# A hybrid block on one core: the order of gathers, convolution taps and step sizes is changed

## The edit

In each feed-forward pass, three more gathers (16 to 18) are issued before the first scatter, and each later one is issued three scatters earlier. The row addresses `trow` are written before the first two sums of the shared expert are added; the third sum is added within the block loop, in a bank of its own. The last chunk of the shared expert runs at blocks 12 to 15 in place of 1 to 4, and its second product no longer waits for all results. The table load for SiLU comes after the copies of `xT`. In front of the scan, the taps of chunks 2 and 3 come before the folds of the step sizes, the folds and splits alternate, and ScalarE's order follows. GpSimd's operations on chunks 1 to 3 are laid at other groups of the scan.

```diff
-        NB, UB, WR = NQ + NE - 1, 16, 4
+        NB, UB, WR, AHEAD = NQ + NE - 1, 16, 4, 3
+        LAST = 3 * WR
...
+        def sum_bank(c):
+            return bank[(4, 5, 7, 6)[c]]
...
             ln_root(a, ln_set(ln, NCH - 1))
-            table(ACT.Silu)
...
                 nc.scalar.activation(xT[:, cols(c)], bank[XB[c]][:], ACT.Copy).then_inc(f["xt"], 1)
+            table(ACT.Silu)
...
-                if 1 <= n <= NI:
-                    shared(NCH - 1, n - 1)
+                if LAST <= n < LAST + NI:
+                    shared(NCH - 1, n - LAST)
...
             for n in range(UB):
                 gather(n)
+            for n in range(UB, UB + AHEAD):
+                gather(n)
             for n in range(NQ):
                 scatter(n)
-                if n + UB < NQ:
-                    gather(n + UB)
+                if n + UB + AHEAD < NQ:
+                    gather(n + UB + AHEAD)
...
-            add_shared(0)
-            add_shared(1)
             nc.vector.tensor_copy(coef[:, 0, :], cnt[:]).then_inc(f["g"], 1)
...
+            v.wait_ge(f["ic"], (k + 1) * RUN["ic"])
+            nc.vector.tensor_scalar(trow[:], bank[6][:, 0:NQ], -1.0, 0.0, ALU.add, ALU.max).then_inc(f["tr_i"], 1)
+
+            add_shared(0)
+            add_shared(1)
...
-            add_shared(2)
...
             for n in range(NB):
                 result(n)
                 if n + WR - 1 < NB:
                     weights(n + WR - 1)
+                if n == 2 * WR:
+                    add_shared(2)
...
                 if c == NCH - 1:
-                    pe.wait_ge(f["by"], (k + 1) * RUN["by"])
-                elif c >= 2:
-                    pe.wait_ge(f["x"], c - 1 + k * RUN["x"])
+                    pe.wait_ge(f["tr_i"], (k + 1) * RUN["tr_i"])
...
-            pe.wait_ge(f["x"], 3 + k * RUN["x"])
+            pe.wait_ge(f["x"], 2 + k * RUN["x"])
...
-            for c in range(2):
-                for h in range(2):
-                    step_size(c, h)
-                for h in range(2):
-                    step_input(c, h)
+            for h in range(2):
+                step_size(0, h)
+            for h in range(2):
+                step_input(0, h)
+            for h in range(2):
+                step_size(1, h)
             for g in range(NG2):
-                c, q = 2 + (g - 1) // 4, (g - 1) % 4
-                if g and c < NCH:
-                    (step_size if q < 2 else step_input)(c, q % 2)
+                c, m = g // NP + 1, g % NP
+                if c == 1 and m in (1, 3):
+                    step_input(c, m // 2)
+                if 1 < c < NCH and m in (1, 2):
+                    step_size(c, m - 1)
+                if 1 < c < NCH and m in (3, 4):
+                    step_input(c, m - 3)
...
             x_silu(1)
+            x_silu(2)
             dt_relu(0)
-            x_silu(2)
+            x_silu(3)
             dt_relu(1)
-            x_silu(3)
...
             taps(0)
             taps(1)
+            taps(2)
+            taps(3)
             dt_folded(0)
-            taps(2)
             dt_folded(1)
-            taps(3)
             bc_split(0)
+            dt_folded(2)
             bc_split(1)
-            dt_folded(2)
             dt_folded(3)
```

More of the change, by code:

```diff
@@ L561, in add_shared @@
                 v.wait_ge(f["l2"], c + 1 + k * RUN["l2"])
-                nc.vector.tensor_tensor(X[:, chunk(c), :], bank[4 + c % 2][:].rearrange("p (n c) -> p n c", c=C),
+                nc.vector.tensor_tensor(X[:, chunk(c), :], sum_bank(c)[:].rearrange("p (n c) -> p n c", c=C),
                                         X[:, chunk(c), :], ALU.add).then_inc(f["x"], 1)
-            add_shared(0)
-            add_shared(1)
             nc.vector.tensor_copy(coef[:, 0, :], cnt[:]).then_inc(f["g"], 1)
@@ L577, in ffn_vector @@
                                          ALU.is_le))
-            v.wait_ge(f["ic"], (k + 1) * RUN["ic"])
-            nc.vector.tensor_scalar(trow[:], bank[6][:, 0:NQ], -1.0, 0.0, ALU.add, ALU.max).then_inc(f["tr_i"], 1)
             nc.vector.tensor_reduce(ebf[:], past[:], AX_X, ALU.add).then_inc(f["g"], 1)
@@ L676, in shared1 @@
                 for b in bs:
+                    if c == NCH - 1 and b == 1:
+                        pe.wait_ge(f["x"], NCH - 1 + k * RUN["x"])
                     if c == NCH - 1 and b >= 2:
@@ L686, in shared2 @@
                 if c == NCH - 1:
-                    pe.wait_ge(f["by"], (k + 1) * RUN["by"])
-                elif c >= 2:
-                    pe.wait_ge(f["x"], c - 1 + k * RUN["x"])
+                    pe.wait_ge(f["tr_i"], (k + 1) * RUN["tr_i"])
                 for n in range(CT):
                     for b in range(NI):
-                        last = nc.tensor.matmul(bank[4 + c % 2][:, n * C:(n + 1) * C],
+                        last = nc.tensor.matmul(sum_bank(c)[:, n * C:(n + 1) * C],
                                                 hsT[c % 2][:, b, n * P:(n + 1) * P], w2[:, b, :],
@@ L781, in ffn_tensor @@
                 layer2(n)
-                if 1 <= n <= NI:
-                    shared1(NCH - 1, (n - 1,))
+                if LAST <= n < LAST + NI:
+                    shared1(NCH - 1, (n - LAST,))
             shared2(3)
@@ L1411, in _ @@
             dt_relu(2)
+            dt_exp(2)
             dt_relu(3)
-            dt_exp(2)
             dt_exp(3)
@@ L1478, in _ @@
                 c_out(2 * g + 2)
-                if c < NCH - 1 and m in (4, 5):
-                    dtx_out(c + 1, m - 4)
+                if c < NCH - 1 and m in (5, 6):
+                    dtx_out(c + 1, m - 5)
                 decays(g + 1, 2)
@@ L1726, in dt_bc @@
                 last.then_inc(m2_mm, 1)
+            x_in(0)
             pe.wait_ge(ld_a, LOADED_A)
@@ L1738, in _ @@
             last.then_inc(st_tr, 1)
-            x_in(0)
             x_turned(2)
@@ L1757, in b_turned @@
                 return last
-            b_turned(0)
-            b_turned(1)
             dt_bc(2)
@@ L1770, in _ @@
             dt_bc(3)
-            b_turned(2)
-            last = b_turned(3)
+            for c in range(NCH):
+                last = b_turned(c)
             last.then_inc(m3_bt, 1)
@@ L1847, in _ @@
                     project_y(c - 1)
-                if c < NCH - 1 and m in (4, 5):
-                    turn_dtx(c + 1, m - 4)
+                if c < NCH - 1 and m in (5, 6):
+                    turn_dtx(c + 1, m - 5)
                 if more:
```

## The program it belongs to

```python
# layer 1: a state-space scan
xz = xn @ W_in.T;  x_part, z = split(xz)
x_conv = silu(depthwise_conv(x_part, conv_w, conv_b))      # 4 taps
dt = softplus(x_conv @ W_dt.T + b_dt);  Bm = x_conv @ W_B.T;  Cm = x_conv @ W_C.T
def step(h, inp):
    h = h * exp(A * dt_t) + xc_t * B_t * dt_t
    return h, sum(h * C_t)
y = (y + x_conv * D) * silu(z);  x = x + y @ W_out.T       # and residuals
# layers 2 and 4: the same feed-forward layer with 8 experts, two for each row
gates = softmax(relu(xf @ Wr1 + br1) @ Wr2 + br2);  tg, ti = top_k(gates, 2)
out = silu(xf @ Ws1 + bs1) @ Ws2 + bs2                     # shared expert
for e in range(8):
    out = out + weight(tg, ti, e) * (silu(xf @ We1[e] + be1[e]) @ We2[e] + be2[e])
# layer 3: causal attention, 16 heads of 8
```

## Baseline

| | us |
|---|---|
| median of 3 runs | 774.4 (771.52 to 775.38) |
| the profiled execution's own time | 774.61 |
| its span in the profile | 772.8 |
| busy: TensorE (PE) | 659.2 (85%) |
| busy: VectorE (DVE) | 538.8 (70%) |
| busy: ScalarE (ACT) | 484.4 (63%) |
| busy: GpSimd (POOL) | 391.4 (51%) |

### One profiled run, no edit

How to read it: one execution, slowest core, us unless ns; L and a number is a source line. 1 busy time by engine, 2 the same in 40 slices (tenths; PEclk the granted TensorE clock), 3 DMA queues, 4 the chain that set the end, 5 groups by cost and what they waited for, 6 DMA issues and landing times.

```text
span 772.8 us, 14364 instructions
## 1 busy us (share of the span) xinstructions
PE 659.2 (85%) x4481; PEld 459.2 (59%) x4493; DVE 538.8 (70%) x1293; ACT 484.4 (63%) x1217; POOL 391.4 (51%) x388
## 2 busy tenths in 40 slices
PE   4895897997997977989988599999999959899891
PEld 2453443544444424779987376667666636799791
DVE  4585798897997993845544678777767747645455
ACT  4758887795895865247655356766666552376560
POOL 4905799788787882074775121022221001547770
PEclk9996799998999998999999589999999979999996
DMA  7800000000000002011112200000000020111115
GB/s 173 247 1 0 1 0 1 0 1 1 1 0 2 0 1 110 1 49 33 52 53 64 84 1 2 1 2 2 1 2 1 2 83 27 32 35 50 52 50 170
DMA packets 24850, 26.84 MB, mean 35 GB/s; under 512 B 5605, under 2 KB 17434, under 8 KB 24778
## 3 DMA queue, kind: packets, MB, share of 16 engines
q1 hardware_dynamic: 20458, 17.29, 7.5%
q0 software_dynamic: 4320, 8.64, 3.8%
HBM read 16.48 MB, written 9.44 MB: 34 GB/s over the span
## 4 chain that ended last, share of the span: by engine, by line
PE 44%; DVE 15%; DMA 3%; issue 2%; ACT 2%; POOL 1%; DVEq 0%; SPq 0%; POOLq 0%
PE banks L753 8%; PE banks L762 8%; PE banks L1093 7%; PE banks L1126 3%; PE banks L1819 3%; PE banks L1107 3%; PE banks L1098 2%; DMA arena<-results 1%; DVE X L657 1%; PE banks L681 1%; DMA arena<-rows_x,trow 1%; DVE arena L556 1%; DVE conv L1610 1%; DVE st_six L280 1%; PE banks L1114 1%
## 5 line engine op out<-in xcount | busy, mean ns | idle before, releaser
L1308 POOL TENSOR_TENSOR conv<-conv,bcr 128x512 f32<-128x512 f32 x128 | 160.2, 1276 | 31.3 <-DVE conv L1610 29.2
L1610 DVE TENSOR_TENSOR_SCAN conv<-decay,banks 128x512 f32<-128x512 f32 x128 | 149.4, 1202 | 18.3 <-PE banks L1819 8.9
L1819 PE MATMUL banks<-conv,ident 128*128 128x512 f32 x256 | 142.8, 641 | 15.3 <-DVE xnT L1617 10.5
L853 ACT ACTIVATE arena<-banks,ngm 128x128 f32<-128x128 f32 (+1 forms) x256 | 86.6, 422 | 69.4 <-DVE ngm L923 69.4
L449 POOL DMA_INDIRECT arena<-rows_x,trow x64 | 63.6, 993 | 65.1 <-DVE trow L580 46.2
L418 ACT ACTIVATE conv<-banks,arena 128x128 f32<-128x128 f32 x240 | 68.4, 368 | 38.3 <-PE banks L753 37.4
L1434 ACT ACTIVATE decay<-arena,Am 128x510 f32<-128x510 f32 x128 | 84.7, 711 | 0.3 <-DVE Am L1633 0.3
L762 PE MATMUL banks<-we,conv 128*128 (+1 forms) x624 | 84.1, 278 | 0.7 <-ACT conv L418 0.7
L455 POOL DMA_INDIRECT results<-arena,trow x64 | 65.2, 1020 | 36.2 <-DVE arena L610 18.1
L1023 POOL TENSOR_SCALAR arena<-arena,own 128x256 f32<-128x256 f32 x28 | 25.3, 920 | 111.0 <-ACT arena L879 111.0
L762 PEld LDWEIGHTS banks<-we,conv 128*128 128x128 f32 x624 | 77.2, 194 | 1.2 <-ACT conv L418 1.1
(11 more groups left out here) (255 smaller groups left out, 1246.0 us busy)
## 6 DMA issues: line engine op xcount, KB each, us to landing
rows_x<-D SPq DMA_DIRECT2D x16, 256.0 KB, 2.4
arena<-results SPq DMA_DIRECT2D x8, 512.0 KB, 6.9
we<-in_L_ffn_We SPq DMA_DIRECT2D x1, 2048.0 KB
we<-in_L_ffn_We SPq DMA_DIRECT2D x8, 256.0 KB
X<-in_L_attn_a_x SPq DMA_DIRECT2D x4, 256.0 KB, 3.7
arena<-rows_x,trow POOLq DMA_INDIRECT x64, 2.6
results<-arena,trow POOLq DMA_INDIRECT x64, 2.3
out<-X SPq DMA_DIRECT2D x4, 256.0 KB, 2.3
```

The source lines that it names most:

```text
L853: last = nc.scalar.activation(PR[:, t % 2, j, at:at + kw], score_bank(t, j)[:, at:at + kw], ACT.Exp, bias=ngm[:, t % 2, h, qt, w:w + 1])
L1308: nc.gpsimd.tensor_tensor(hst[:, u, :], hst[:, u, :], Csb[:, i % 2, :], ALU.mult).then_inc(m3_hc, 1)
L1610: nc.vector.tensor_tensor_scan(hst[:, u, :], decay[:, u, :, :].rearrange("p b t -> p (b t)"), src[:], 0.0, ALU.mult, ALU.add).then_inc(m3_ ...
L1819: nc.tensor.matmul(bank[4 + h][:], ident[:], hst[:, u, :], start=(m == 0 and u < 2), stop=(m == NP - 1 and u >= 2)).then_inc(m3_ns, 1)
```

## A guess before measuring

The kernel was taken as a chain of stages, the change acting on three, each bound by something else. Gains of 7.0 + 2 x (0.8 + 1.7 + 5.2) = 22.4 us gave 752 us, range 745 to 761, faster 0.95.

## Measured

The kernel now needs 2.7% less time.

The kernel after the change took 752.46 us (median of 4 runs, 750.6 to 756.65) against 773.9 us before in the same comparison; the ratio is 0.9733, with a 95% interval of 0.9685 to 0.9782. The profiled execution after the change took 753.17 us, its span is 751.4 us against 772.8 us.

A forecast was written before the change was run, and what follows sets the result against it.

The forecast's parts named there:

- In front of the scan: Before the scan: all taps in front fill VectorE's idle 6.69 us, last fold and exponential about 6.5 us earlier.
- GpSimd's step operations in the scan: In the scan: chunk 1's step inputs move from its start to its middle; 0 to 2 us gained, 0.5 taken.
- The table load behind the copies: Start of each feed-forward pass: the 1.28 us load is hidden, less reciprocal and bias that then show; 0.8 us.
- Addresses first: Each feed-forward pass: additions of 1.20 us and small operations leave the front of the row addresses; gathers start 1.7 us earlier.
- Gathers ahead: Expert blocks: three early gathers bring the last some 8 us earlier, covering 5.4 us lost; 5.2 us counted per pass.
- The slower case: Scan and blocks: GpSimd, nearly full, sets both, with no gain from the rest; 790 us, chance of slower 0.02.

## Looking back

### Why the prediction was right

The prediction was 752 us (745 to 761), faster with 0.95; 752.46 us was measured. The two stalls were named rightly; of the smaller terms some were too small and some too large, and that they cancel is partly luck. Step by step:

**The main cause.** The kernel is faster because two stalls in its order of work are gone. In each of the two feed-forward passes, GpSimd issues gathers and scatters on one queue, one about every 1.3 us, so a pair takes 2.6 to 2.7 us where an expert block takes 1.90 us; before the change the last gathers fell behind, and the nine blocks up to that of the last gather took 22.51 us, after it 17.11 us. With three early gathers and the later shared expert both put back the kernel took 761.23 us and the block loops 92.0 and 90.8 us, as before (92.2 and 91.8), against 86.3 and 85.5 us after. In front of the scan, VectorE no longer idles 6.69 us; with its and ScalarE's order alone put back the idle time returned (6.62 us) and the kernel took 759.99 us.

**In front of the scan: 6.5 us predicted.** The prediction had all taps of the convolution fill VectorE's idle stretch. Right: the table load of the logarithms came 6.42 us earlier, and 7.0 us later again with VectorE's and ScalarE's order put back. TensorE's new order stayed in that kernel, so it does not make this gain by itself; whether it is needed for it was not tried.

**GpSimd's step operations in the scan: 0 to 2 us, 0.5 taken.** The prediction moved some of these operations to other groups of the scan and gave that little, as GpSimd's total stays the same. The term was too small, since the total is not what counts: with one operation in each of eight groups GpSimd needs 6.14 us a group where the scan's group takes 5.64 us, and groups 2 to 7 of the 32 took 35.8 to 36.4 us in the three kernels with the old placing (before, with it alone put back, and with three other parts put back too) and 33.8 us in the five with the new one. With the old placing alone put back the whole scan was only 0.4 us longer, but groups 24 and 25 ran at a granted clock of 0.91 there (18.1 us) and at 0.82 in the kernel after (19.2 us); at a like clock the placing is worth about 1.6 us by estimate. Of the 2.4 us by which the scan is shorter than before, 2.0 lie in groups 2 to 7 and 0.75 in the first two groups, whose cause stays open; the rest adds up to -0.3, with clock changes of 1.0 and -1.2 in it.

**The table load behind the copies: 0.8 us a pass.** Square root to rows went from 1.82 us (295.90 to 297.72) to 0.74 us in the first pass, and from 1.82 us (629.12 to 630.94) to 0.84 us in the second, so 1.1 and 1.0 us. The Trainium skill, "ScalarE: Activation LUTs", section "What ACT_TABLE_LOAD costs", gives about 1283 ns for the load and about 1380 ns more for a drain. The load took 1.28 us here too, but the next activation stood right behind it (296.22 + 1.28 = 297.50, next start 297.51), so the measurement decides for the smaller cost.

**Addresses first: gathers 1.7 us earlier.** This step was over-sized. The prediction took two additions of 1.20 us and a few small operations from in front of the row addresses. From the copy of the chosen experts' numbers to the addresses the time fell from 16.6 to 15.3 us, by 1.3 us in both passes. The sum counted all of VectorE's work taken from there, but the addresses also need TensorE's products, which come behind products of the shared expert: VectorE waits 0.85 us for them now.

**Gathers ahead: 5.2 us a pass.** The prediction had three early gathers bring the last one some 8 us earlier. The size held: from the third block to the last scatter 81.0 us became 75.5 us, 5.5 us (338.31 to 419.31, and 327.99 to 403.49). The reason was half of it. Early gathers alone, with the shared expert put back, do suffice (block loops 86.9 and 86.8 us), and the last gather was issued 62.1 us behind the addresses where it was 70.2, so 8.1 us earlier, as predicted; but the later shared expert alone, with the gathers put back, also keeps more than half of it (88.5 and 87.9 us), which the prediction did not see. With its pieces moved to blocks 12 to 15, GpSimd's first scatter starts 25.2 us behind the addresses in place of 28.6, while the work ahead of the late blocks stays the same in sum: a lead of 3.5 us, where 5.4 us had been lacking. The Trainium skill says in "DMA: Bandwidth & Descriptors", section "Anatomy of one DMA — SWDGE (gpsimd) path", that a wait for a semaphore is made by the issuing sequencer ahead of dispatch, not by the DMA engines. The traces agree as far as they go: a gather is issued only after the scatter in front of it, and with the gathers put back the chain runs from a block's result at 382.39 us over the scatter that waited for it, issued at 383.05 us, to the gather at 384.37 us.

**The sum.** 22.4 us were predicted, 21.4 us measured. Up to the scan's end 7.0 us were predicted and 8.8 us came (6.4 + 2.4). In the block loops 10.4 us were predicted and 12.2 us came (5.9 + 6.3). For the table load and the addresses 5.0 us were predicted, and the stretches that hold them gave 0.9 us (1.1 - 0.2); 0.5 us went at the end. So the hit within 1.0 us is partly luck: 3.6 us too little in some terms stand against 4.1 us too much in others.

What these stretches lack goes in good part with a lower clock. In the first pass, from the normed rows to the copy of the chosen numbers took 13.67 us against 12.83, at a granted clock of 0.75 against 0.87. At the start of attention the full clock came back 35.6 us behind the last scatter, before the change after 31.1 us. The stretch from there to the second pass's addresses took 243.1 us in this trace, but 240.5 to 240.7 us in the four kernels with the same code there in which the clock was back after 29.9 to 31.6 us, about 2.4 us less than the 243.0 us of before; it took 243.0 and 244.7 us in the two where it was back after 35.6 and 39.6 us.

**The slower case.** The prediction's case for slower was GpSimd setting the pace in scan and blocks. In the blocks GpSimd does issue almost without a break, but its last scatters wait for the last blocks again; in the scan it was the old placing that went over GpSimd's limit. The price of the case was added up wrongly: 2 x 3 x 1.3 + 10 x 1.25 = 20.3 us on 774.4 us make 795 us and not 790.

### What to carry to other kernels

Where one queue issues both the loads ahead of a loop and the stores behind it, count its issue time per turn against the loop's turn: if it is longer, the lead of the loads shrinks each turn, and what helps is a larger lead, fewer issues behind the start, or work moved so that the loop's late part comes later. Two such remedies may share one slack: put back one at a time they cost 2.2 and 0.6 us in a pass here, together 5.7 us, so they are tried together too. An engine with room on average can still be over its limit in some turns of a loop, so its work is counted turn by turn. When an operation is taken from in front of a wait, look at when what is waited for is ready, since no more than that is won.

### What the runs showed of the hardware

TensorE's granted clock cost time in places that the change does not touch. At the start of attention it is at half, 1.2 GHz, after the engine has worked little while the results were loaded back, and how long it stays there differs between traces though the code there is the same. Windows of the kernel after (stretch, length, busy time and instructions of PE, PEld, DVE, ACT and POOL, then the granted clock as a share of 2.4 GHz, DMA share and GB/s):

```profile
411.00:417.00 6.00, 0.66 (x2) 0.29 (x2) 5.57 (x24) 1.39 (x4) 1.86 (x3) 0.50 0.56 203
417.00:438.50 21.50, 18.82 (x94) 11.96 (x94) 12.65 (x36) 9.20 (x26) 1.57 (x4) 0.50 0.00 1
438.50:444.00 5.50, 5.25 (x46) 4.02 (x46) 3.92 (x12) 2.62 (x8) 0.71 (x1) 0.95 0.00 0
```

And of the kernel with the shared expert put back:

```profile
408.40:414.50 6.10, 0.66 (x2) 0.29 (x2) 5.62 (x24) 1.37 (x4) 1.83 (x3) 0.50 0.53 198
414.50:432.00 17.50, 14.80 (x66) 9.80 (x68) 10.82 (x33) 7.42 (x21) 1.60 (x4) 0.50 0.00 1
432.00:437.00 5.00, 5.00 (x52) 3.70 (x51) 3.22 (x7) 2.68 (x9) 0.00 (x0) 0.96 0.00 0
```

After the same start, the second and third windows show the half clock lasting 21.5 us in one and 17.5 us in the other, with nothing changed in that code. The length of the stretch goes with this: in the seven kernels that share the code between the last scatter and the second pass's addresses, it took 240.5 to 240.7 us where the full clock was back after 29.9 to 31.6 us, 243.0 and 243.1 us where it was back after 35.6 us, and 244.7 us after 39.6 us. In the scan, too, two groups at the turn from one chunk to the next took 18.1 us at a granted clock of 0.91 and 19.1 to 19.3 us at 0.82. So a part of a sum below some 4 us is not read from two traces without a look at the clock of each stretch.

The second thing is in front of the scan. Two kernels have TensorE's new order with VectorE's old one: the logarithms' table was loaded at 65.0 us in one and at 67.4 us in the other, against 64.4 us before. The granted clock from 52 to 66 us was 0.88, 0.76 and 0.95 in these three; that the clock is the reason was not tried by itself.
